# Attention probabilities turned by VectorE block transposes and a DRAM scratch instead of by TensorE

## The chip, the core and the metric

The kernel is one program on one core of a Trainium2 chip. The metric is the device time of one execution in microseconds (us), lower is better. The engines are named as the profile names them: PE is TensorE (PEld its weight loads), DVE is VectorE, ACT is ScalarE, POOL is GpSimd, SP is SyncE, which here only issues DMAs.

## The reference, cut to what matters

The reference is one decoder layer in float32: latent self-attention, a cross-attention, and a mixture of experts, each added to the stream `x`. The change touches only the first part:

```python
c_kv = _lin(hidden_states, W_DKV_w, W_DKV_b)
k = _lin(c_kv, W_UK_w, W_UK_b).reshape(b, s, H, D)
v = _lin(c_kv, W_UV_w, W_UV_b).reshape(b, s, H, D)
c_q = _lin(hidden_states, W_DQ_w, W_DQ_b)
q = _lin(c_q, W_UQ_w, W_UQ_b).reshape(b, s, H, D)
...
scores = jnp.einsum('bqhd,bkhd->bhqk', q, k) * scale
probs = jax.nn.softmax(scores, axis=-1)
attn = jnp.einsum('bhqk,bkhd->bqhd', probs, v).reshape(b, s, H * D)
output = _lin(attn, W_O_w, W_O_b)
```

There are 4 sequences of 512 tokens, 16 heads, a latent `c_kv` of 128 and a latent `c_q` of 384 features.

## The kernel before

Products of float32 accuracy are made from two parts: each operand is kept as a high part (`fp32r`, written by ACT with `copy`) and a low part (the rest, written by DVE with `low`), and `mm3` issues three matmuls of 512 columns (lines 268, 269, 270 of the kernel before) for one product. The kernel folds the heads' weights: `fold` makes `m_sb` (query and key weights) and `n_sb` (value and output weights) for each head, so that a unit of attention works on the latents `cqT`, `ckvT` and `ckv` alone.

A **unit** is one head of one sequence; there are 64. A **lap** is 8 units (two heads); the middle laps are a hardware loop (`laps`). Every engine runs its own hand-written list `iteration(u, lap)`, and the order of these lists, with semaphores between the engines, is all that sets the order of work. One iteration u works on several units at once, in four quarters s = 0 to 3, one for each tile of 128 query rows:

- PE: the scores of unit u+1, tile s (3 matmuls, banks 0 and 1); four 128x128 transposes of the softmax tile s of unit u (line 1303, banks 2 and 3); the query product of unit u+2 (9 matmuls, bank 4, in quarters 0 and 2); one quarter of the value product of unit u-1 (3 matmuls, bank 5); and in quarters 1 and 3 an output product (6 matmuls, banks 6 and 7). That is 45 matmuls and 16 transposes a unit. Four units of each lap but the last also have a fold in quarter 3.
- DVE: for each tile the row maximum of the scores (line 956), the reciprocal of the row sum (line 945), the low part of the transposed tile (`pT`, line 898); once a unit the low part of the query product (`qT`), of the value product (`mixT`), and two adds of output tiles into `resid` (line 983).
- ACT: for each tile the exponential (line 730) and the high part of the transposed tile (`pT`, line 683); once a unit the high parts of `qT` and `mixT`.
- POOL: for each tile the normalisation `probs = probs * rowinv` (line 596).
- SP: in each lap two loads of a head's weights (`pack`) and 7 or 8 stores of zeros (256 KB each, line 526).

So a probability tile goes exponential (ACT), reciprocal (DVE), normalisation (POOL), transposes (PE), high part (ACT), low part (DVE), value product (PE).

## Time and profile before

| what | us |
|---|---|
| median of 3 runs | 1568.42 (1567.51 to 1571.18) |
| span of the profiled execution, first to last instruction | 1565.2 |
| first scores of the attention units to the last output product | 92 to 935 |

The span is that of one execution under the profiler. What the median has beyond it, 3.2 us, lies around the instructions. The views of the page list busy time by engine and by group of instructions; busy times of matmuls overlap one another, since each is recorded for longer than the step from one to the next.

### The profile page before, as it was taken

How to read it: one execution, taken by the hardware profiler on the slowest of the kernel's cores; microseconds unless marked ns; L12 is line 12 of the kernel's file. 1: busy time of each engine (PE TensorE's matmuls, PEld its weight loads, DVE VectorE, ACT ScalarE, POOL GpSimd, SP SyncE). 2: the span in 40 equal slices, each digit the busy share in tenths (PEclk: the TensorE clock that was granted, in tenths of full speed). 3: DMA queues.
4: the chain of work that ended last, by engine and by line, in shares of the span. 5: the costliest groups of instructions: out<-in, count | busy, mean ns of one | idle time of the engine just before them, and what ended most of it. 6: DMA issues, size and time to landing. Idle time of an engine off the chain costs nothing.

```text
span 1565.2 us, 24752 instructions
## 1 busy us (share of the span) xinstructions
PE 1480.8 (95%) x7820; PEld 1254.2 (80%) x7821; DVE 888.5 (57%) x1825; ACT 678.5 (43%) x1426; POOL 605.7 (39%) x449
## 2 busy tenths in 40 slices
PE   5889999999999999999999987898999999999996
PEld 4768888888888878888888875778899888888995
DVE  5646666666666666666666667755533232323554
ACT  3345455554554554545545544433323444434221
POOL 0045454444544544545444661102452222331332
PEclk9999999999999999999999998997999999999998
DMA  4000202001002020010020000012451443342453
GB/s 165 16 1 7 78 1 70 16 0 69 15 2 82 0 69 15 0 69 15 0 69 1 23 26 13 1 56 83 155 196 55 165 142 136 123 179 84 147 161 108
DMA packets 39819, 102.20 MB, mean 65 GB/s; under 512 B 5760, under 2 KB 5760, under 8 KB 38368
## 3 DMA queue, kind: packets, MB, share of 16 engines
q1 hardware_dynamic: 24368, 48.54, 9.2%
q0 software_dynamic: 10080, 42.61, 7.8%
q10 hardware_dynamic: 5328, 10.49, 1.8%
q8 instruction: 26, 0.43, 0.1%
q14 instruction: 17, 0.14, 0.0%
HBM read 56.53 MB, written 36.70 MB: 60 GB/s over the span
## 4 chain that ended last, share of the span: by engine, by line
PE 72%; DMA 7%; DVE 7%; ACT 6%; issue 4%; POOL 1%; ACTq 1%; DVEq 0%; POOLq 0%; SPq 0%
PE bank L268 20%; PE bank L270 19%; PE bank L269 19%; PE bank L1303 6%; DMA picked<-sorted_rows,choice_row 4%; DMA rows<-sorted_rows 3%; DVE qT L901 2%; PE bank L1439 1%; ACT qT L735 1%; PE bank L1231 1%; ACT probs L730 1%; PE bank L1403 1%; PE bank L1224 1%; PE bank L1228 1%; DVE xnT L898 1%
## 5 line engine op out<-in xcount | busy, mean ns | idle before, releaser
L596 POOL TENSOR_SCALAR probs<-probs,rowinv 128x512 f32<-128x512 f32 x256 | 400.7, 1565 | 441.3 <-DVE rowinv L945 439.3
L683 ACT ACTIVATE pT<-bank 128x512 fp32r<-128x512 f32 x272 | 162.4, 598 | 364.1 <-PE bank L1303 354.9
L898 DVE SCALAR_TENSOR_TENSOR pT<-bank,pT 128x512 fp32r<-128x512 f32 x272 | 186.8, 687 | 63.6 <-ACT pT L683 63.5
L956 DVE TENSOR_REDUCE negmax<-bank 128x1 f32<-128x512 f32 x256 | 174.7, 682 | 60.2 <-PE bank L270 60.1
L730 ACT ACTIVATE probs<-bank,negmax 128x512 f32<-128x512 f32 x256 | 175.4, 685 | 36.2 <-DVE negmax L956 36.2
L268 PE MATMUL bank<-ew,xT 128*128 128x352 f32 (+1 forms) x544 | 182.3, 335 | 1.8 <-DVE xT L898 1.5
L270 PE MATMUL bank<-ew,xT 128*128 128x352 f32 (+1 forms) x544 | 176.5, 324 | 0.0
L269 PE MATMUL bank<-ew,xT 128*128 128x352 f32 (+1 forms) x544 | 176.2, 324 | 0.0
L1303 PEld LDWEIGHTS bank<-ident,probs 128*128 128x128 f32 x1024 | 127.6, 140 | 34.3
L1303 PE MATMUL bank<-ident,probs 128*128 128x128 f32 x1024 | 153.5, 272 | 0.0
L983 DVE TENSOR_TENSOR resid<-resid,bank 128x512 f32<-128x512 f32 x128 | 88.0, 688 | 95.3 <-PE bank L270 95.3
L632 POOL TENSOR_TENSOR ew<-ew_raw,ew 128x1408 f32 (+5 forms) x29 | 65.0, 2266 | 191.6 <-ACT ew L683 191.6
L268 PE MATMUL bank<-pT,ckv 128*128 128x512 f32 x256 | 116.5, 455 | 2.8 <-DVE mixT L898 2.8
L1173 DVE TENSOR_TENSOR hid<-silu_g,bank 128x352 f32<-128x352 f32 x68 | 35.4, 521 | 135.8 <-ACT silu_g L817 135.8
L268 PEld LDWEIGHTS bank<-ew,xT 128*128 128x128 f32 x544 | 103.3, 190 | 4.2 <-DVE xT L898 2.3
L268 PE MATMUL bank<-ckvT,qT 128*128 128x512 f32 x256 | 101.6, 397 | 5.2 <-DVE qT L901 5.0
L269 PEld LDWEIGHTS bank<-ew,xT 128*128 128x128 f32 x544 | 103.6, 190 | 0.0
L270 PEld LDWEIGHTS bank<-ew,xT 128*128 128x128 f32 x544 | 103.0, 189 | 0.0
L270 PE MATMUL bank<-ckvT,qT 128*128 128x512 f32 x256 | 101.4, 396 | 0.0
L269 PE MATMUL bank<-pT,ckv 128*128 128x512 f32 x256 | 101.1, 395 | 0.0
L270 PE MATMUL bank<-pT,ckv 128*128 128x512 f32 x256 | 101.0, 395 | 0.0
L268 PE MATMUL bank<-n_sb,mixT 128*128 (+1 forms) x256 | 101.0, 395 | 0.0
(198 smaller groups left out, 3113.0 us busy)
## 6 DMA issues: line engine op xcount, KB each, us to landing
sorted_rows<-zero_rows SPq DMA_DIRECT2D x56, 256.0 KB, 3.6
ew_raw<-gate_up_w POOLq DMA_DIRECT2D x10, 1408.0 KB, 6.1
pack<-heads_w SPq DMA_DIRECT2D x16, 576.0 KB, 4.1
rows<-sorted_rows SPq DMA_DIRECT2D x36, 256.0 KB
sorted_rows<-y_out ACTq DMA_DIRECT2D x36, 256.0 KB, 2.1
rows<-xn SPq DMA_DIRECT2D x32, 256.0 KB
ew_raw<-down_w POOLq DMA_DIRECT2D x20, 256.0 KB, 6.6
resid<-x SPq DMA_DIRECT2D x4, 1024.0 KB, 10.9
```

Of the source, the lines that this page charges most:

```text
L268: pe.matmul(acc, lhs[1], rhs[0], start=first, stop=False)
L269: pe.matmul(acc, lhs[0], rhs[1], start=False, stop=False)
L270: return pe.matmul(acc, lhs[0], rhs[0], start=False, stop=final)
L596: pool.tensor_scalar(probs[:, s, :], probs[:, s, :], rowinv[:, n % 8:n % 8 + 1], None, ALU.mult).then_inc(probs_ready, 1)
L632: op = pool.tensor_tensor(ew[0:rws, pos % 2, 1, c0:c1], ew_raw[0:rws, c0:c1], f32(ew[0:rws, pos % 2, 0, c0:c1]), ALU.subtract)
L683: return act.activation(dst, src, ACT.Copy, scale=scale)
L730: act.activation(probs[:, s, :], bank[s % 2][:], ACT.Exp, bias=negmax[:, n % 8:n % 8 + 1], accum_out=rowsum[:, n % 8:n % 8 + 1]).then_inc( ...
L898: return dve.scalar_tensor_tensor(dst, src, scale, f32(hi), ALU.mult, ALU.subtract)
L956: dve.tensor_reduce(negmax[:, n % 8:n % 8 + 1], bank[s % 2][:], AX.X, ALU.max, negate=True).then_inc(negmax_ready, 1)
L983: dve.tensor_tensor(resid[:, t, :], resid[:, t, :], bank[6 + m % 2][:], ALU.add).then_inc(out_added, 1)
L1173: dve.tensor_tensor(hid[:], silu_g[:], bank[1][:, 0:EH], ALU.mult).then_inc(hid_ready, 1)
L1303: op = pe.transpose(bank[2 + s % 2][:, k * P:(k + 1) * P], probs[:, s, k * P:(k + 1) * P], ident[:])
```

## The change

In the middle of the attention stage the softmax tiles no longer go through PE.

- DVE turns each normalised tile with `dve.transpose`, which transposes 32x32 blocks, into a new buffer `blocks` (`flip`). To have the rows come out in order, the columns of `cqT` are stored in a permuted order (`tokens` in `latent`).
- SP stores `blocks` to a DRAM scratch `flip_dram` (two DMAs of 512 KB a unit, rows of 1 KB) and loads it back, with the blocks in their places, into the low half of `pT` (four DMAs of 256 KB a unit, 32 partitions and rows of 2 KB each). The loads of a unit wait until both stores have landed and until the value product two units earlier is done.
- ACT makes the high part of the whole `pT` of a unit in one instruction (128x2048), POOL the low part in one instruction, in place (line 637 of the kernel after). ACT takes over the normalisation of tiles 2 and 3; POOL keeps tiles 0 and 1.
- The value product now works on unit u-2 (before: u-1), in quarters 1 to 3, and the output product on unit u-3, three matmuls in each quarter, into four banks (2, 3, 6, 7) that collect two units. There is one iteration more at the end.
- The single counter `att_*` is split into counters for queries, values and folds; the zero stores and the weight loads are put between the new DMAs, one zero store a unit.

The core of the diff:

```diff
+    flip_dram = nc.dram_tensor("flipped_probs", [RING, P, P // BLK, 2, QT * 2 * BLK], F32, kind="Internal").ap()
...
+        blocks = sb("blocks", [P, 2, P // BLK, QT, 2 * BLK], F32, mid)
...
+                def store(h):
+                    sp.wait_ge(flipped, QT * n + 2 * h + 2 + lap * (QT * LAP))
+                    sp.dma_start(flip_dram[n % RING, :, :, h, :],
+                                 blocks[:, h].rearrange("p b c f -> p b (c f)")).then_inc(flip_stored[n % 2][h], 16)
+
+                if has(n):
+                    store(0)
+                if has(u):
+                    for h in range(2):
+                        sp.wait_ge(flip_stored[u % 2][h], slot_wait(u, lap, 16))
+                    hold(sp, v_product, u - 1 + lap * LAP)
+                    for k in range(P // BLK):
...
+                    sp.dma_start(sorted_dram[bass.ds(i * P, P), :], zero_rows[:]).then_inc(zeroed, 16)
+                if has(n):
+                    store(1)
...
+                if has(u - 1):
+                    part = pT[:, (u - 1) % 2]
+                    pool.wait_ge(flip_high, u + lap * LAP)
+                    pool.tensor_tensor(part[:, 1, :], f32(part[:, 1, :]), f32(part[:, 0, :]),
+                                       ALU.subtract).then_inc(flip_low, 1)
...
-                    if has(u):
-                        act.wait_ge(att_product, split_no("T", u, s, lap))
-                        copy(pT[:, u % 2, 0, :, s * P:(s + 1) * P],
-                             bank[2 + s % 2][:].rearrange("p (k c) -> p k c", k=QT)).then_inc(att_high, 1)
...
+                    if s == 2 and has(u - 1):
+                        act.wait_ge(flip_loaded[(u - 1) % 2], slot_wait(u - 1, lap, 16 * (P // BLK)))
+                        copy(pT[:, (u - 1) % 2, 0, :], f32(pT[:, (u - 1) % 2, 1, :])).then_inc(flip_high, 1)
...
+                def flip(n):
+                    unit, s = n // QT, n % QT
+                    h = s // 2
+                    if s < 2:
+                        dve.wait_ge(probs_pool, 2 * unit + s + 1 + 2 * LAP * lap)
+                    else:
+                        dve.wait_ge(probs_act, 2 * unit + s - 1 + 2 * LAP * lap)
+                    if unit and s % 2 == 0:
+                        dve.wait_ge(flip_stored[(unit - 1) % 2][h], slot_wait(unit - 1, lap, 16))
+                    dve.transpose(blocks[:, h, :, :, BLK * (s % 2):BLK * (s % 2 + 1)].rearrange("p b c j -> p c b j"),
+                                  probs[:, s, :]).then_inc(flipped, 1)
...
-                    if has(u):
-                        dve.wait_ge(att_high, split_no("T", u, s, lap))
-                        low(pT[:, u % 2, 1, :, s * P:(s + 1) * P], bank[2 + s % 2][:].rearrange("p (k c) -> p k c", k=QT),
-                            pT[:, u % 2, 0, :, s * P:(s + 1) * P]).then_inc(att_split, 1)
...
+                    if has((n - 2) // QT):
+                        flip(n - 2)
...
+                    if has(q) and s == 0:
+                        if q:
+                            pe.wait_ge(q_split, q + units_done)
+                        if fold_of(u - 1):
+                            pe.wait_ge(f_split, fold_no(u - 1, lap))
...
+                        query(0)
+                        query(1)
...
-                        for k in range(QT):
-                            op = pe.transpose(bank[2 + s % 2][:, k * P:(k + 1) * P], probs[:, s, k * P:(k + 1) * P], ident[:])
-                        op.then_inc(att_product, 1)
```

On **PE**, a quarter with a query product before, in the middle of the stage (`ckvT,qT` are scores, `ident,probs` the transposes, `cqT,m_sb` the query product):

```order
L268 MATMUL bank<-ckvT,qT 128x512 [waits exp_done]
L269 MATMUL bank<-ckvT,qT 128x512
L270 MATMUL bank<-ckvT,qT 128x512
L1299 REGISTER_ALU
L1301 REGISTER_ALU [waits probs_ready]
L1303 MATMUL bank<-ident,probs 128x128 [waits att_split]
L1303 MATMUL bank<-ident,probs 128x128 x3
L268 MATMUL bank<-cqT,m_sb 128x512 [waits att_split]
```

And the first quarter of an iteration now:

```order
L282 MATMUL bank<-ckvT,qT 128x512 [waits exp_done]
L283 MATMUL bank<-ckvT,qT 128x512
L284 MATMUL bank<-ckvT,qT 128x512
L282 MATMUL bank<-cqT,m_sb 128x512 [waits q_split]
L283 MATMUL bank<-cqT,m_sb 128x512
L284 MATMUL bank<-cqT,m_sb 128x512
L282 MATMUL bank<-cqT,m_sb 128x512
L283 MATMUL bank<-cqT,m_sb 128x512
L284 MATMUL bank<-cqT,m_sb 128x512
L282 MATMUL bank<-n_sb,mixT 128x512 [waits v_split]
```

The transposes are gone, and the query product and the first output product (`n_sb,mixT`) stand right behind the scores.

On **ACT**, one unit before (`probs` is the exponential, `pT` the high part of a transposed tile):

```order
L683 ACTIVATE pT<-bank 128x4x128 [waits att_product]
L730 ACTIVATE probs,rowsum<-bank,negmax 128x512 [waits negmax_ready]
L683 ACTIVATE pT<-bank 128x4x128 [waits att_product]
L730 ACTIVATE probs,rowsum<-bank,negmax 128x512 [waits negmax_ready]
L683 ACTIVATE pT<-bank 128x4x128 [waits att_product]
L730 ACTIVATE probs,rowsum<-bank,negmax 128x512 [waits negmax_ready]
L735 ACTIVATE qT<-bank,qb_now 128x512 [waits att_product]
L683 ACTIVATE pT<-bank 128x4x128 [waits att_product]
L730 ACTIVATE probs,rowsum<-bank,negmax 128x512 [waits negmax_ready]
```

And one unit now (`probs<-probs,rowinv` is a normalisation), from the value part of one unit to that of the next:

```order
L725 ACTIVATE mixT<-bank 128x512 [waits v_product]
L769 ACTIVATE probs,rowsum<-bank,negmax 128x512 [waits flipped,negmax_ready]
L725 ACTIVATE probs<-probs,rowinv 128x512 [waits rowinv_ready]
L769 ACTIVATE probs,rowsum<-bank,negmax 128x512 [waits flipped,negmax_ready]
L789 ACTIVATE qT<-bank,qb_now 128x512 [waits q_product]
L769 ACTIVATE probs,rowsum<-bank,negmax 128x512 [waits flipped,negmax_ready]
L725 ACTIVATE pT<-pT 128x2048 [waits flip_loaded0]
L769 ACTIVATE probs,rowsum<-bank,negmax 128x512 [waits flipped,negmax_ready]
L725 ACTIVATE probs<-probs,rowinv 128x512 [waits rowinv_ready]
```

Four copies out of PSUM became one long copy that waits for a DMA, and it stands ahead of the exponential of tile 3, a normalisation and the next `mixT`.

On **SP**, one unit now, in a place where a weight load falls:

```order
L550 DMA pT<-flipped_probs 32x4x512 [waits v_product,flip_stored01,flip_stored00]
L550 DMA pT<-flipped_probs 32x4x512 x3
L518 DMA pack<-heads_w 128x1152 [waits refold_product]
L561 DMA sorted_rows<-zero_rows 128x512
L539 DMA flipped_probs<-blocks 512x1x256 [waits flipped] x2
```

Before, only the `pack` and the `zero_rows` rows stood there; the stores of the second half of one unit and of the first half of the next now follow each other, and the loads come behind them.

## Rows read from the trace of the kernel before

**Rows 1.** The page: busy time by engine (part 1), then the chain by line (part 4).

```profile
PE 1480.8 (95%) x7820; PEld 1254.2 (80%) x7821; DVE 888.5 (57%) x1825; ACT 678.5 (43%) x1426; POOL 605.7 (39%) x449
...
PE bank L268 20%; PE bank L270 19%; PE bank L269 19%; PE bank L1303 6%; DMA picked<-sorted_rows,choice_row 4%; DMA rows<-sorted_rows 3%; DVE qT L901 2%; PE bank L1439 1%; ACT qT L735 1%; PE bank L1231 1%; ACT probs L730 1%; PE bank L1403 1%; PE bank L1224 1%; PE bank L1228 1%; DVE xnT L898 1%
```

**Rows 2.** Windows: length, busy us (count) of each engine, clock, DMA share, GB/s.

```profile
455.00:560.00 105.00, 104.08 (x527) 84.86 (x526) 68.45 (x137) 53.32 (x117) 50.08 (x32) 1.00 0.09 31
```

**Rows 3.** Chain in order of time, 490 to 530 us: start, length, what.

```profile
505.40 0.44 PE bank L1303 x4
507.47 0.24 PE bank L269
```

**Rows 4.** Timeline of PE around one row of transposes: start, duration, engine, line.

```profile
505.00 0.40 PE L270 MATMUL bank<-ckvT,qT 128*128 128x512 f32 x1
505.24 0.60 PE L1303 MATMUL bank<-ident,probs 128*128 128x128 f32 x4
...
505.59 0.48 PE L268 MATMUL bank<-cqT,m_sb 128*128 128x512 f32 x1
...
505.91 0.40 PE L269 MATMUL bank<-cqT,m_sb 128*128 128x512 f32 x1
...
506.14 0.40 PE L270 MATMUL bank<-cqT,m_sb 128*128 128x512 f32 x1
```

**Rows 5.** Groups by form: line, engine, out<-in, count | busy us, mean ns | idle before.

```profile
L596 POOL TENSOR_SCALAR probs<-probs,rowinv 128x512 f32<-128x512 f32 x256 | 400.7, 1565 | 441.3 <-DVE rowinv L945 439.3
L898 DVE SCALAR_TENSOR_TENSOR pT<-bank,pT 128x512 fp32r<-128x512 f32 x272 | 186.8, 687 | 63.6 <-ACT pT L683 63.5
L730 ACT ACTIVATE probs<-bank,negmax 128x512 f32<-128x512 f32 x256 | 175.4, 685 | 36.2 <-DVE negmax L956 36.2
L956 DVE TENSOR_REDUCE negmax<-bank 128x1 f32<-128x512 f32 x256 | 174.7, 682 | 60.2 <-PE bank L270 60.1
L683 ACT ACTIVATE pT<-bank 128x512 fp32r<-128x512 f32 x272 | 162.4, 598 | 364.1 <-PE bank L1303 354.9 <-PE bank L1384 9.2
...
L683 ACT ACTIVATE mixT<-bank 128x512 fp32r<-128x512 f32 x64 | 37.9, 593 | 10.2 <-PE bank L270 10.1
...
L883 DVE TENSOR_SCALAR xn<-resid,moments,rstd 128x512 f32<-128x512 f32 x48 | 27.8, 627 | 6.5 <-POOL rstd L578 6.5
...
L632 POOL TENSOR_TENSOR ew<-ew_raw,ew 128x1408 f32 x8 | 25.8, 3221 | 191.3 <-ACT ew L683 191.3
...
L632 POOL TENSOR_TENSOR ew<-ew_raw,ew 128x1024 f32 x8 | 19.1, 2390 | 0.0
...
L683 ACT ACTIVATE ew<-ew_raw 128x1408 f32 x14 | 18.5, 1372 | 0.0
```

**Rows 6.** Timeline of one fold: its end on PE, its two parts.

```profile
571.79 1.03 PE L1228 MATMUL bank<-uvb,pack 128*128 x8
...
572.86 0.49 ACT L683 ACTIVATE m_sb<-bank 128x384 fp32r<-128x384 f32 x1 [0.57 <-PE bank L1228]
...
573.53 0.55 DVE L898 SCALAR_TENSOR_TENSOR m_sb<-bank,m_sb 128x384 fp32r<-128x384 f32 x1
```

**Rows 7.** DMA issues: out<-in, queue, count, KB each, median us to landing.

```profile
sorted_rows<-y_out ACTq DMA_DIRECT2D x36, 256.0 KB, 2.1
...
ctx_raw<-ctx_t SPq DMA_DIRECT2D x4, 512.0 KB, 4.3
```

**Rows 8.** Windows in which only one kind of transfer runs, columns as in rows 2.

```profile
12.00:16.00 4.00, 1.17 (x6) 1.20 (x7) 2.76 (x11) 0.00 (x0) 1.05 (x1) 1.00 1.05 388
...
578.00:580.00 2.00, 2.00 (x13) 1.65 (x12) 0.70 (x2) 0.60 (x2) 1.74 (x2) 1.00 1.05 405
```

**Rows 9.** Windows of the stage's first and last units, columns as in rows 2.

```profile
95.00:110.00 15.00, 11.45 (x49) 8.59 (x48) 8.63 (x19) 7.95 (x19) 9.66 (x7) 0.89 0.00 0
...
900.00:925.00 25.00, 22.15 (x110) 17.73 (x109) 14.71 (x26) 10.71 (x21) 18.28 (x12) 1.00 0.06 23
925.00:950.00 25.00, 18.97 (x83) 14.40 (x81) 18.41 (x38) 11.64 (x22) 9.72 (x7) 0.80 0.11 38
```

More of the change, by code:

```diff
@@ L426, in split_bank, with laps @@
         def split_bank(n):
-            return bank[2 + n % 2]
-        def laps(eng, iteration, before):
+            return bank[{1: 4, 2: 1}.get(n, 2 + n % 2)]
+        def laps(eng, iteration, before, loops=UNITS // LAP - 2):
             for u in range(-2, LAP):
                 iteration(u, 0)
-            with eng.Fori(0, UNITS // LAP - 2) as lap:
+            with eng.Fori(0, loops) as lap:
                 for u in range(LAP, 2 * LAP):
                     iteration(u, lap)
-            for u in range(UNITS - LAP, UNITS + 3):
+            for u in range((loops + 1) * LAP, UNITS + 4):
                 before.get(u, none)()
@@ L537, in _ @@
+            laps(sp, iteration, {}, loops=UNITS // LAP - 3)
+            sp.wait_ge(q_product, UNITS)
             sp.dma_start(qkw_raw[:], qk_w).then_inc(mixw_loaded, 16)
@@ L721, in iteration @@
                 for s in range(QT):
-                    if has(u):
-                        act.wait_ge(att_product, split_no("T", u, s, lap))
-                        copy(pT[:, u % 2, 0, :, s * P:(s + 1) * P],
-                             bank[2 + s % 2][:].rearrange("p (k c) -> p k c", k=QT)).then_inc(att_high, 1)
+                    if s == 0 and has(u - 3):
+                        w = u - 3
+                        act.wait_ge(v_product, w + 1 + lap * LAP)
+                        copy(mixT[:, w % 2, 0, :], bank[5][:]).then_inc(v_high, 1)
@@ L726, in iteration @@
                     if has(u + 1):
[L727 to L732 removed]
+                        exponent(s)
+                    if s == 0 and has(u):
+                        normalize(u, 3)
@@ L948, in iteration @@
                 tiles = lap * (QT * LAP)
-                q, v = u + 2, u - 1
+                q, w = u + 2, u - 3
+                def flip(n):
[9 more added lines that the diff above has]
+                                  probs[:, s, :]).then_inc(flipped, 1)
                 for s in range(QT):
                     n = QT * (u + 1) + s
+                    if s == 0 and has(w):
+                        dve.wait_ge(v_high, w + 1 + lap * LAP)
+                        low(mixT[:, w % 2, 1, :], bank[5][:], mixT[:, w % 2, 0, :]).then_inc(v_split, 1)
                     if has((n - 1) // QT):
@@ L977, in iteration @@
                         dve.tensor_copy(ob_row, bank[4][:]).then_inc(ob_ready, 1)
-                    if outs_of(u, s):
-                        bb, i = outs_of(u, s)
-                        m = QT * bb + i
-                        t = QT * (bb % B) + i
-                        dve.wait_ge(out_ready, m + 1 + lap * (QT * LAP // 2))
-                        dve.tensor_tensor(resid[:, t, :], resid[:, t, :], bank[6 + m % 2][:], ALU.add).then_inc(out_added, 1)
-                    if s == 3 and has(v):
-                        dve.wait_ge(att_high, split_no("V", v, 0, lap))
-                        low(mixT[:, v // 2 % 2, v % 2, 1, :], bank[5][:], mixT[:, v // 2 % 2, v % 2, 0, :]).then_inc(att_split, 1)
             def mixing_weights():
@@ new lines, in iteration @@
+                    if has(q) and s == 1:
+                        query(2).then_inc(q_product, 1)
+                    if has(w):
+                        bb, j = w // 2, w % 2
+                        if s == 0:
+                            pe.wait_ge(v_split, w + 1 + units_done)
+                        if j == 0:
+                            hold(pe, out_added, QT * (bb - 1) + s + 1 + lap * (QT * LAP // 2) if bb else 0)
+                        slot = (w // LAP + lap) % 2
+                        op = mm3(pe, bank[OUT_BANKS[s]][:], both(mixT[:, w % 2], slice(s * P, (s + 1) * P)),
+                                 (n_sb[:, slot, 0, j, :], n_sb[:, slot, 1, j, :]), j == 0, j == 1)
+                        if j:
+                            op.then_inc(out_ready, 1)
@@ L1318, in iteration @@
+                    if has(v) and s:
+                        if s == 1:
+                            pe.wait_ge(flip_low, v + 1 + units_done)
+                            hold(pe, v_split, v + units_done)
+                        for c in ((0,), (1, 2), (3,))[s - 1]:
+                            op = value(c)
+                        if s == QT - 1:
+                            op.then_inc(v_product, 1)
                     if s == 3 and fold_of(u):
```

207 lines of the change are left out of this document (104 added, 103 removed).

## The prediction

> **What bounds the kernel now.** Read the page's busy shares first: PE is busy 95% of the span, no other engine over 57%, and the chain that ended last runs for some 58% over the three matmul lines and for 6% over line 1303, the transposes [rows 1]. Then the middle of the attention stage alone. A window of 105 us holds one lap, 8 units with 4 folds: PE is busy for 104.1 of it at the full granted clock, DVE 68.5, ACT 53.3, POOL 50.1, and the DMA engines work a tenth of the time [rows 2]. Busy matmuls overlap, so the chain in order of time must say whether PE is really the path, and it does: it steps from matmul to matmul at 0.24 us and over each four transposes in 0.44 us [rows 3]. The timeline shows the same: normal steps are 0.23 us, and between the matmul at 505.00 and that at 505.91 lie two such steps and 0.45 us of transposes [rows 4]. A lap adds up so: 360 matmuls by 0.232 are 83.5 us, 32 rows of transposes by 0.44 are 14.1, and about 6 to 7 are left for four folds.
>
> **What PE gets rid of.** 256 rows of transposes by 0.44 us [rows 3] are 113 us, all on the path. Nothing is added on PE; a plain unit of 45 matmuls would take 10.44 us where it took 12.2. Whether PE reaches that depends on four others, unit by unit.
>
> **DVE** swaps four low parts of 0.687 [rows 5] for four block transposes. No row shows one. The nearest rows are the same shape in one pass: 0.627 from SBUF to SBUF and 0.687 [rows 5]; the slow end is two passes, 1.25. I take 0.69, since an element per lane and step is what every DVE row of this shape costs. DVE then stays at 68.5 / 8 = 8.6 us a unit, under 10.44; at 1.25 it has 10.8.
>
> The Trainium skill, page "VectorE: DVE Perf Modes", section "The three transpose paths", gives 311 ns for a 128x128 bf16 transpose by VectorE; a tile here is four of them, by that page 1.24 us as an estimate. No run here shows it yet; the rival on DVE below gives its time.
>
> **ACT** had 6.7 us a unit. It loses four copies (2.4), gains two normalisations (0.6 each, the SBUF-side price being unknown; 0.5 to 0.7) and one copy of 2048 columns. Copies of 512 and 1408 columns took 0.598 and 1.372 [rows 5], so 0.86 ns a column, and 1.92 for 2048. Sum 7.4: it fits, but in order. **POOL** had 6.3, loses two normalisations of 1.565 and gains a subtraction of 2048 columns: 2.390 and 3.221 for 1024 and 1408 [rows 5], 2.16 ns a column, so 4.61. Sum 7.7: it fits. Neither is on the path by its sum.
>
> **The DMA.** Fixed part: 256 KB alone land in 2.1 us [rows 7], of which 0.65 is their time at 405 GB/s [rows 8]: 1.45. A 512 KB store at that rate takes 1.3. The loads are the unknown, 1 MB a unit in pieces of 32 partitions, which no row shows. Fast end: 388 GB/s as while `resid` is loaded [rows 8], 2.7 us. Slow end: `ctx_raw`, the nearest row, since it too reads rows of 2 KB out of DRAM in a steady stage: 512 KB in 4.3 us [rows 7], 2.85 beyond the fixed part, so 5.7 us for 1 MB. I take 5.7. Stores in rows of 1 KB may cost double, 2.6 each. SP issues the loads when the value product two units back ends, behind the store of the next unit's first half. So they land after the iteration's start by 0.1 + 1.45 + 1.3 + 5.7 = 8.5 us; bounds 5.5 and 9.9.
>
> The Trainium skill, page "SBUF — State Buffer", section "Door 1: The DMA port swizzle", says that 32 partitions reach 8 of the 16 ports, about 218 GB/s. By it the loads would take 4.8 us and land at 7.7, and the sum below would be about 1496. No run here shows it yet.
>
> **The loop through ACT.** Let an iteration begin with its first scores. The scores of tile 2 are matmuls 25 to 27, done at 6.4 us; row maximum 0.68, exponential 0.69: 7.8. Behind it ACT waits for the loads, then copies 1.92, then comes the exponential of tile 3 (0.69), a normalisation (0.6) and the high part of `mixT` (0.59), then DVE's low part (0.69), and with hand-offs of 0.1 PE may start the next output product. From 7.8 that is 12.4; PE would come to it at step 54, 12.5 us. So without a late load this loop is just covered. In odd units an add more stands ahead of DVE's maximum of tile 2 and shows with some 0.6 us, an instruction of this shape [rows 5]. With the load at 8.5 every plain unit loses about 0.6 us, odd and even alike. POOL's subtraction then ends at 8.5 + 1.92 + 4.61 = 15.0; the value product that needs it comes at step 66, 15.3, and is covered.
>
> Of 64 units 28 carry a fold and 6 lie in the first and last iterations; 30 by 0.6 are 18 us. In a fold unit the fold itself gives the loads time, but a new wait appears: the query product now stands three steps behind the fold, and before it more than ten. A fold's end at 572.82 is followed by its high part and its low part, ending at 574.08 [rows 6]; three steps cover 0.7 of these 1.3 us, and ACT may still be at a normalisation. I take 0.9 (0.6 to 1.3): 28 by 0.9 is 25 us. Behind PE's wait stand the query product, the outputs and the next scores; behind SP's waits stand the zero stores and weight loads, for which nobody is in a hurry.
>
> **First and last units.** The path of a tile before its value product grows by a store (2.8), a load (4.2 to 7.2), the longer copy (1.3) and POOL's part less DVE's low part (3.9), 12 to 15 us. Some of it is covered at the end by 48 steps of older units, 11 us, and at the start by the scores of one more unit, 5. Before, PE was already idle there for 3.6 of 15 us at the start with a mean granted clock of 0.89, and idle 2.9 and 6.0 of 25 at the end, with 0.80 in the last window, so part of it at the lower level of 1.2 GHz [rows 9]. I add 10 us (4 to 18).
>
> **Sum.** -113 + 18 + 25 + 10 = -60: a span of 1565.2 - 60 = 1505, and with the 3.2 us by which the median lies above the span, 1508.
>
> **Rivals.**
> - *Forecast*, 1508: loads land at about 8.5 and each plain unit loses half a us or more. Chance 0.45.
> - *The loads are early* (fast end, 5.5): only the adds in odd units remain, 0.2 a unit on average. -113 + 6 + 25 + 10 = -72, so 1496; with folds and ends at their low bounds about 1475. For it speaks that the queue was nearly empty [rows 2]. Chance 0.22.
> - *The loads are late or the stores slow* (9.9): 2.0 us lost in each plain unit, 60 in all, and some 15 in the fold units. -113 + 60 + 25 + 15 + 10 = -3, so about 1565. Between this and the forecast lies a continuum; chance 0.14, half of it over 0.2% faster.
> - *The block transpose takes two passes*: DVE has 10.8 us of work in a 10.44 us unit, and in its order nothing to catch up with; units of about 11.4. -113 + 36 x 0.9 + 35 + 10 = -36, so 1532. Chance 0.05.
> - *The DMA queue becomes the bound, and the kernel is slower*: one queue carries loads, two stores, zeros and a quarter of a weight load a unit, and the loads of a unit wait until its second store has landed, which itself queues behind the loads before it. With 5.7 + 2 x 1.3 + 0.65 + 0.4 and a landing of 0.7 that cycle is 10.0 us, hidden; with stores of 2.6 and loads of 7.5 it is 14.5. It decides from the point where the loads land later than about 10 us. Each us beyond costs about 45 (30 plain units, half of the others): at 11 us 1611. Against it speaks 405 GB/s in the zero stores [rows 8]; for it, that none of these shapes has been seen. Chance 0.14.
>
> **How the numbers follow.** The likeliest is 1508. The range goes from 1472 (early loads, cheap ends) to 1578 (a little past the late loads); below it I leave 0.06, above it 0.12. About 0.2% is what a measurement here can tell from no change. Faster by more: 0.45 + 0.22 + 0.05 + 0.07 = 0.79. Within 0.2%: 0.05. Slower: 0.16.
>
> **What would show it.** Right: no transposes of `probs` on PE; PE's steps still 0.23 us; a lap of about 96 us; block transposes near 0.69; the 2048-column copy near 1.9 and the subtraction near 4.6; PE's idle time named after the split of a fold, about 25 us, and after `mixT`, about 18; ACT's long copy waiting for a DMA. Wrong: PE's idle time at the value product, after POOL (the subtraction is longer than 5); DVE busy over 10 us a unit; SP waiting long for its own stores; a granted clock below full in the middle laps.

## The result, and the profile after

The changed kernel took 1549.4 us (median of 4 runs, 1545.6 to 1552.1) against 1568.0 for the kernel before: a ratio of 0.988, 95% interval 0.9855 to 0.9905. So it is faster, by 18.6 us, and the forecast was 1508: the direction was right and the time lies in the range, but two thirds of the gain that was worked out did not come. The profiled execution spans 1547.6 us against 1565.2. The comparison below is between these two spans, 17.6 us apart.

The page first: busy time by engine, the chain by line, the groups of the new work (line, engine, operation, out<-in, count | busy us, mean ns | idle before and releaser), and the new loads (KB each, median us to landing).

```profile
PE 1391.3 (90%) x6796; PEld 1155.9 (75%) x6797; DVE 874.5 (57%) x1825; ACT 729.1 (47%) x1362; POOL 697.7 (45%) x385
...
PE bank L282 16%; PE bank L284 15%; PE bank L283 15%; DMA pT<-flipped_probs 8%; DMA rows<-sorted_rows 3%; SPq L550 2%; DMA flipped_probs<-blocks 2%; DMA picked<-sorted_rows,choice_row 2%; PE bank L1511 2%; ACT probs L725 1%; DVE blocks L1015 1%; ACT probs L769 1%; ACT ew L725 1%; PE bank L1475 1%; PE bank L1293 1%
...
L637 POOL TENSOR_TENSOR pT<-pT 128x2048 fp32r<-128x2048 f32 x64 | 293.6, 4587 | 128.6 <-ACT pT L725 126.9
...
L1015 DVE STREAM_TRANSPOSE blocks<-probs 128x512 f32<-128x512 f32 x256 | 179.5, 701 | 2.0 <-POOL probs L628 2.0
...
L725 ACT ACTIVATE pT<-pT 128x2048 fp32r<-128x2048 f32 x64 | 122.2, 1910 | 34.1 <-DMA pT<-flipped_probs 33.9
...
pT<-flipped_probs SPq DMA_DIRECT2D x256, 256.0 KB, 6.1
```

PE is busy 90% of the span instead of 95% [rows 1]; its transposes are gone from the chain, and 8% of it now runs over the loads of `pT`. The new operations have the sizes that were taken for them: block transpose 701 ns (0.69 us taken), long copy 1910 (1.92), subtraction 4587 (4.61). So the prices of the instructions are not what failed.

Where the time went is read by three landmarks on PE, the same instructions in both kernels: the bias matmul of the first fold of kind M (query and key weights) among the attention units (unit 4) and of the last (unit 53), and the first product of `pT` and `xnT` in the next stage, the cross-attention, which the kernel calls mixing. The rows are one line's records: count, shortest/median/longest ns, first and last start in us; first two of before, then two of after.

```profile
L1226 PE MATMUL bank<-uqb,pack x28: 169/210/250, 152.9 to 795.6; 128*128 x24, 128*128 128x1 f32 x4
L268 PE MATMUL bank<-pT,xnT x64: 387/395/775, 954.9 to 1055.7; 128*128 128x512 f32 x64
```

```profile
L1291 PE MATMUL bank<-uqb,pack x28: 169/210/250, 159.9 to 760.1; 128*128 x24, 128*128 128x1 f32 x4
L282 PE MATMUL bank<-pT,xnT x64: 387/393/774, 938.4 to 1039.2; 128*128 128x512 f32 x64
```

| stretch | before | after | difference | transposes taken out (1.76 us a unit) | so other costs | predicted |
|---|---|---|---|---|---|---|
| start, to unit 4's fold (5 units) | 152.9 | 159.9 | +7.0 | -8.8 | +15.8 | |
| laps, unit 4 to unit 53 (49 units) | 642.7 | 600.2 | -42.5 | -86.2 | +43.7 | 24 x 0.6 + 25 x 0.9 = 36.9 |
| drain, to the first mixing product (10 units) | 159.3 | 178.3 | +19.0 | -17.6 | +36.6 | |
| both ends together | | | | | +52.4 | 10 + 6 x 0.6 + 3 x 0.9 = 16.3 |
| rest | 610.3 | 609.2 | -1.1 | | | 0 |

The laps cost about what was forecast, 7 us more. The two ends cost 36 us more, and that is nearly the whole miss of 42.

Not all of the start belongs to the change. In this profile the first scores begin at 95.46 us and in that of the kernel before at 91.84: PE's steps between 25.9 and 29.3 us, long before the attention units, are 0.43 us instead of 0.23. In e7_zeros_late and e8_all below, whose code up to there is the same, the first scores begin at 92.0 and 92.5. So 3.6 of the 15.8 us lie ahead of the units, and why those steps are longer is not settled. From the first scores on, PE is idle for 13.5 us up to unit 4's fold where it was 3.9 before, and that is most of the other 12.2.

In the laps, a window of 105 us as in [rows 2], then the whole start; of the second also the row of before (columns as in rows 2).

```profile
455.00:560.00 105.00, 97.22 (x424) 76.28 (x423) 71.73 (x149) 62.70 (x116) 64.96 (x26) 1.00 0.80 205
...
92.00:150.00 58.00, 42.88 (x156) 30.88 (x156) 32.72 (x68) 31.44 (x61) 27.84 (x13) 0.91 0.57 153
```

```profile
92.00:150.00 58.00, 54.26 (x262) 43.18 (x262) 37.11 (x75) 31.97 (x73) 33.54 (x22) 0.97 0.00 1
```

In the laps PE went from 104.1 busy us of 105 to 97.2; 424 instructions where there were 527, transposes included. At the start it is busy 42.9 of 58 us where it was 54.3, at a mean granted clock of 0.91. Its first value product there, in the timelines of before and of after, begins 20.1 and 32.7 us behind the first scores:

```profile
111.92 0.39 PE L268 MATMUL bank<-pT,ckv 128*128 128x512 f32 x1
```

```profile
128.17 0.79 PE L282 MATMUL bank<-pT,ckv 128*128 128x512 f32 x1 [1.74 <-POOL pT L637]
```

PE's waits name whom it waits for (engine, tile, line, releaser: us in all, times, longest), over the whole run and, for comparison with the experiments, between 250 and 750 us:

```profile
PE bank L282 <- DVE mixT L953: 53.8, 36, 13.2
PE bank L282 <- DVE n_sb L953: 15.9, 14, 2.3
...
PE bank L282 <- ACT probs L769: 8.8, 7, 2.1
...
PE bank L282 <- DVE m_sb L953: 7.1, 14, 0.6
```

```profile
PE bank L282 <- DVE mixT L953: 19.2, 20, 1.8
PE bank L282 <- DVE n_sb L953: 10.6, 10, 1.2
PE bank L282 <- DVE m_sb L953: 5.5, 11, 0.5
```

The fold waits (`n_sb` and `m_sb`) are 23.0 us where 25 were forecast. The waits for `mixT` are 53.8 where 18 were, and more than half of them lie outside the laps (23.3 inside). The waits for exp (`probs`) all lie in the start.

The drain in windows, before and after (columns as in rows 2):

```profile
795.57:954.89 159.32, 149.75 (x728) 120.87 (x727) 105.83 (x212) 76.72 (x162) 86.30 (x58) 0.96 0.05 16
```

```profile
760.08:938.43 178.35, 142.12 (x570) 109.14 (x569) 102.71 (x211) 86.61 (x152) 109.01 (x50) 0.89 0.55 142
```

PE is idle for 36.2 us instead of 9.6: 26.7 of the 36.6 us are waits. Without its 17.6 us of transposes its busy time should fall from 149.8 to 132.1; it is 142.1. But for three matmuls that now lie behind the landmark, these 10 us are slower steps, at a mean granted clock of 0.89 instead of 0.96.

The longest wait, 13.22 us, is here: PE's timeline, then the chain of waits through it (start, length, what).

```profile
889.87 0.80 PE L282 MATMUL bank<-n_sb,mixT 128*128 128x512 f32 x1 [13.22 <-DVE mixT L953]
```

```profile
871.17 6.68 DMA flipped_probs<-blocks
...
879.19 0.43 SPq L550
...
881.09 6.43 DMA ctx_raw<-ctx_t
887.54 1.06 ACT ctxT L725
888.60 0.49 ACT mixT L725
889.12 0.70 DVE mixT L953
889.87 0.80 PE bank L282
890.66 0.43 PE bank L283
...
893.20 0.23 PE bank L283
```

Read it backwards. PE waits for DVE's half of `mixT` of unit 61, DVE for ACT's half, and ACT had done the work that stands ahead of it in its list: the first copies of the next stage (`mixing_weights`, called ahead of iteration 64), which wait for `ctx_raw`. That load leaves SP at 881.1, behind the last loads of `pT`, which wait for their own store. And after this wait PE's clock is granted at its lower level, 1.2 GHz (0.52 between 889.8 and 893.2 us): a step takes 0.43 us for some 3 us, then 0.23.

In the laps the late loads do show through ACT's list, as forecast. ACT's timeline of one unit without a fold, and PE's next output product:

```profile
501.57 1.92 ACT L725 ACTIVATE pT<-pT 128x2048 fp32r<-128x2048 f32 x1 [1.48 <-DMA pT<-flipped_probs]
...
504.05 0.71 ACT L725 ACTIVATE probs<-probs,rowinv 128x512 f32<-128x512 f32 x1
504.67 0.58 ACT L725 ACTIVATE mixT<-bank 128x512 fp32r<-128x512 f32 x1
```

```profile
506.21 0.50 PE L282 MATMUL bank<-n_sb,mixT 128*128 x1 [1.61 <-DVE mixT L953]
```

SP had issued these loads so (start, length, count):

```profile
491.39 0.52 SPq L539 DMA_DIRECT2D flipped_probs<-blocks  x1
492.28 2.28 SPq L550 DMA_DIRECT2D pT<-flipped_probs  x4
```

The iteration had begun at 491.25, so the loads were in at 10.3 us, not 8.5; ACT loses 1.48 and PE 1.61. From the late copy to PE's product it is 4.6 us, the 4.6 of the prediction's loop (7.8 to 12.4).

This unit is no exception in its loads: over the 41 iterations that begin between 250 and 750 us they land 7.6 to 10.6 us after the first scores, median 9.7. But it is in its wait. ACT's copy in the next iteration, which began at 502.35, stands so, with no wait ahead of it:

```profile
512.74 1.91 ACT L725 ACTIVATE pT<-pT 128x2048 fp32r<-128x2048 f32 x1
```

PE's wait of 1.61 us lies early in that iteration and shifts all that follows it, so ACT comes to the copy only 10.4 us after the first scores, when the loads are in. A late load therefore costs time only in every other unit: the four iterations of a lap that wait for `mixT` wait some 0.4, 1.4, 0.4 and 1.7 us. The two long waits are the ones ahead of which ACT stood waiting for the loads; the two short ones come without a late load, from ACT's list alone.

### The profile page after: what moved, and what is told of

Same layout as the page of the kernel before. It is cut to its first block, busy times and chain, and to the rows that moved or that the text cites. A ratio compares the mean times of both kernels' runs of the same rounds, so it can differ in the third digit from the quotient of the medians.

```text
span 1547.6 us, 22535 instructions
## 1 busy us (share of the span) xinstructions
PE 1391.3 (90%) x6796; PEld 1155.9 (75%) x6797; DVE 874.5 (57%) x1825; ACT 729.1 (47%) x1362; POOL 697.7 (45%) x385
## 4 chain that ended last, share of the span: by engine, by line
PE 52%; DMA 17%; DVE 10%; ACT 9%; issue 6%; SPq 3%; POOL 1%; ACTq 1%; DVEq 0%; POOLq 0%
PE bank L282 16%; PE bank L284 15%; PE bank L283 15%; DMA pT<-flipped_probs 8%; DMA rows<-sorted_rows 3%; SPq L550 2%; DMA flipped_probs<-blocks 2%; DMA picked<-sorted_rows,choice_row 2%; PE bank L1511 2%; ACT probs L725 1%; DVE blocks L1015 1%; ACT probs L769 1%; ACT ew L725 1%; PE bank L1475 1%; PE bank L1293 1%
## 5 line engine op out<-in xcount | busy, mean ns | idle before, releaser
L637 POOL TENSOR_TENSOR pT<-pT 128x2048 fp32r<-128x2048 f32 x64 | 293.6, 4587 | 128.6 <-ACT pT L725 126.9
L628 POOL TENSOR_SCALAR probs<-probs,rowinv 128x512 f32<-128x512 f32 x128 | 200.6, 1568 | 191.8 <-DVE rowinv L1000 191.7
L1015 DVE STREAM_TRANSPOSE blocks<-probs 128x512 f32<-128x512 f32 x256 | 179.5, 701 | 2.0 <-POOL probs L628 2.0
L283 PE MATMUL bank<-ew,xT 128*128 128x352 f32 (+1 forms) x544 | 176.1, 324 | 0.0
L282 PE MATMUL bank<-n_sb,mixT 128*128 (+1 forms) x256 | 107.0, 418 | 53.8 <-DVE mixT L953 53.8
L725 ACT ACTIVATE pT<-pT 128x2048 fp32r<-128x2048 f32 x64 | 122.2, 1910 | 34.1 <-DMA pT<-flipped_probs 33.9
L282 PE MATMUL bank<-ckvT,qT 128*128 128x512 f32 x256 | 109.1, 426 | 10.4 <-ACT probs L769 8.8
L725 ACT ACTIVATE probs<-probs,rowinv 128x512 f32<-128x512 f32 x144 | 102.6, 714 | 16.6 <-DVE rowinv L1080 15.8
L282 PEld LDWEIGHTS bank<-n_sb,mixT 128*128 128x128 f32 x256 | 49.2, 192 | 78.9 <-DVE mixT L953 40.3
L872 ACT ACTIVATE silu_g<-bank 128x352 f32<-128x352 f32 x68 | 31.5, 464 | 154.4 <-PE bank L284 154.4
L282 PE MATMUL bank<-pT,ckv 128*128 128x512 f32 x256 | 102.5, 400 | 1.7 <-POOL pT L637 1.7
L283 PE MATMUL bank<-n_sb,mixT 128*128 (+1 forms) x256 | 103.1, 403 | 0.0
L284 PE MATMUL bank<-n_sb,mixT 128*128 (+1 forms) x256 | 102.6, 401 | 0.0
```

The costliest lines, as they stand in the source:

```text
L282: pe.matmul(acc, lhs[1], rhs[0], start=first, stop=False)
L283: pe.matmul(acc, lhs[0], rhs[1], start=False, stop=False)
L284: return pe.matmul(acc, lhs[0], rhs[0], start=False, stop=final)
L628: pool.tensor_scalar(probs[:, s, :], probs[:, s, :], rowinv[:, n % 8:n % 8 + 1], None, ALU.mult).then_inc(probs_pool, 1)
L637: pool.tensor_tensor(part[:, 1, :], f32(part[:, 1, :]), f32(part[:, 0, :]), ALU.subtract).then_inc(flip_low, 1)
L725: return act.activation(dst, src, ACT.Copy, scale=scale)
```

## The experiments

Each run has its kernel before beside it on the same chip, and ratios are to that. The stretches of the table are read from each kernel's own profile in the same way; two kernels with the same code in a stretch differ there by about 3 us (in the start by up to 8, with the granted clock between 92 and 150 us from 0.85 to 0.97).

| kernel | median us | ratio, 95% interval | start | laps | drain |
|---|---|---|---|---|---|
| before | 1568.0 | | 152.9 | 642.7 | 159.3 |
| changed | 1549.4 | 0.988 (0.9855 to 0.9905) | 159.9 | 600.2 | 178.3 |
| e1_ctx_early | 1545.7 | 0.9843 (0.9807 to 0.988) | 163.2 | 603.5 | 170.5 |
| e2_act_order | 1538.9 | 0.9822 (0.9793 to 0.985) | 164.2 | 591.7 | 173.1 |
| e3_value_early | 1577.1 | 1.0043 (1.0024 to 1.0061) | 165.4 | 634.8 | 172.7 |
| e4_turns_back | 1633.0 | 1.0411 (1.038 to 1.0443) | 164.9 | 666.4 | 192.2 |
| e5_fold_early | 1521.7 | 0.9706 (0.9669 to 0.9742) | 160.3 | 575.3 | 176.1 |
| e6_ends | 1513.4 | 0.9658 (0.9632 to 0.9685) | 160.3 | 578.1 | 163.5 |
| e7_zeros_late | 1538.9 | 0.9803 (0.9765 to 0.984) | 157.9 | 592.4 | 177.2 |
| e8_all | 1504.4 | 0.9599 (0.9574 to 0.9624) | 153.7 | 570.9 | 163.4 |
| e9_value_pe | 1561.6 | 0.997 (0.9951 to 0.9988) | 160.4 | 612.1 | 177.0 |
| e10_loads_first | 1500.0 | 0.9578 (0.9555 to 0.96) | 152.2 | 573.9 | 163.1 |
| e11_hooks_late | 1497.4 | 0.9551 (0.9533 to 0.957) | 160.6 | 573.9 | 158.4 |
| e12_both | 1497.3 | 0.9559 (0.9545 to 0.9573) | 152.6 | 575.6 | 158.5 |

**The price of the removed transposes: e4_turns_back.**

```
                             hold(pe, v_split, v + units_done)
+                            for i in range(QT * QT):
+                                k = i % QT
+                                pe.transpose(bank[5][:, k * P:(k + 1) * P], ident[:], ident[:])
```

> One edit: PE does 16 transposes of the identity again per unit, as many and as large as the kernel before did of the probabilities, into the value's bank just ahead of the value product; nothing reads them, all else is as in the changed kernel. Theory (the price of the removed step is right, what was mis-sized are the waits that came in its place): PE bounds the laps, each unit costs 4 x 0.44 = 1.76 us more, 113 us over 64 units: 1650 to 1665. Rival (the laps are no longer bound by PE but by a loop of ACT, DVE and the trip, in which PE's waits of some 7 us a lap lie): the transposes fill these waits first, 56 us of the 113 vanish, 1600 to 1612. A price of 0.30 for a row of transposes, with the rest as in the theory, would give 1626.

It took 1633, between the two expectations. The laps grew by 66.2 us over 49 units, 1.35 a unit instead of 1.76. PE's waits between 250 and 750 us say why:

```profile
PE bank L282 <- DVE n_sb L953: 10.4, 10, 1.2
...
PE bank L282 <- DVE mixT L953: 1.2, 3, 0.5
```

The fold waits stand as they were; those for `mixT` are nearly gone, because the transposes now fill them. They were 19.2 us in 500 us of 12.25 a unit, 0.47 a unit, and 1.35 + 0.47 is 1.82. Without that sum the price can be read in the four iterations of a lap in which neither kernel waits for `mixT` (units 4 to 7 of a lap, counted from 0): they are 1.73 to 1.77 us longer in e4. So the price of 1.76 was right, and it comes in full where PE has no wait for `mixT`; a quarter of what is removed in the laps comes back as that wait.

**The wait for mixT: e2_act_order.** In ACT's iteration:

```
                         copy(mixT[:, w % 2, 0, :], bank[5][:]).then_inc(v_high, 1)
+                    if s == 0 and has(u):
+                        normalize(u, 2)
...
-                    if s == 3 and has(u + 1):
-                        normalize(u + 1, 2)
```

> One edit: on ACT the normalisation of query block 2 (0.71 us) goes from ahead of the mixT copy to behind it. Theory (the laps): PE waits for mixT 26 times, 23.7 us in all, between 245 and 850 us, because ACT reaches its copy late, with 0.71 us of normalisation just ahead; each wait of about 0.9 us shrinks by up to 0.71, some 3.2 us a lap, 20 to 26 us over the run: 1523 to 1530. Rival (the trip through DRAM): what holds ACT is its wait for the loads of pT, and the normalisation placed later makes the transpose of block 2, the store and so the next loads later by the same 0.7 us, which comes back to the mixT copy: under 8 us gained, 1541 to 1550.

It took 1538.9, a gain of 10 us against the changed kernel where the theory wanted 20 to 26 and the rival under 8. The waits for `mixT` fell from 20 to 11 and from 19.2 to 13.3 us, while ACT's wait for the loads rose from 14.5 to 21.4 (PE, then ACT, 250 to 750 us):

```profile
PE bank L282 <- DVE mixT L953: 13.3, 11, 1.8
```

```profile
ACT pT L725 <- DMA pT<-flipped_probs: 21.4, 16, 2.4
```

Both are in part right. The shorter list ahead of the copy takes away the short waits, those without a late load. The 11 that remain average 1.2 us, and ahead of each ACT had waited for the loads; with a faster PE it waits for them 16 times instead of 11.

**The loads: e7_zeros_late.** Of each store of zeros on SP only 8 rows stay in the laps:

```
-                    sp.dma_start(sorted_dram[bass.ds(i * P, P), :], zero_rows[:]).then_inc(zeroed, 16)
+                    sp.dma_start(sorted_dram[bass.ds(i * P, 8), :], zero_rows[0:8, :]).then_inc(zeroed, 16)
...
+            for i in range(UNITS - LAP):
+                sp.dma_start(sorted_dram[i * P + 8:(i + 1) * P, :], zero_rows[8:P, :]).then_inc(zeroed, 16)
```

> The changed kernel with one edit: of the 56 stores of zeros (256 KB each) that stand in the laps behind the loads of pT, 8 rows in 128 remain; the other 120 rows are written after the context loads, in the mixing stage, where the DMA engines were idle. Theory (the trip through DRAM): the loads land late because the zeros are 256 KB of the 1.8 MB that every unit moves; without them the loads take 6.1 us less some 15%, ACT's waits for them (14.5 us between 250 and 750 us) nearly vanish, and with them those of PE's waits for mixT that stand behind a late pT copy, about a third of 19.2 us: 8 to 12 us gained over the run, 1537 to 1542. Rival (ACT's and DVE's own order, not the trip): the waits for mixT stay, under 3 us gained, 1546 to 1552.

1538.9, a gain of 10.5, in the theory's range. But in the profiles 3.5 us of the difference lie ahead of the first scores, where nothing was edited; the laps give 7.8. ACT's wait for the loads and PE's for `mixT`, 250 to 750 us:

```profile
ACT pT L728 <- DMA pT<-flipped_probs: 8.4, 10, 1.0
```

```profile
PE bank L282 <- DVE mixT L956: 13.1, 20, 1.1
```

ACT waits 8.4 us instead of 14.5, PE 13.1 instead of 19.2: the same 6.1 in both. So "the loads are late and cost through ACT" is shown, though ACT's waits do not nearly vanish as the theory had it. The 256 KB of zeros a unit cost 0.16 us a unit in the laps (7.8 us in 49 units); the prediction had counted them as work for which nobody is in a hurry.

**The fold: e5_fold_early** (on top of e2_act_order). On PE the block `if s == 3 and fold_of(u)` moves from behind the value product to just behind the scores of step 3.

> The kernel e2_act_order with one more edit: on PE the fold stands at the start of step 3, behind the scores, instead of at its end, behind the output and the value product; on ACT its copy then follows exp of block 3 at once. Theory (the laps): the query waits for DVE's half of the fold because PE has only one step of scores (0.7 us) between the fold and the query; 1.4 us more are given, so the waits of 1.1 us for n_sb and 0.5 us for m_sb go: 14 x 1.1 + 14 x 0.5 = 23 us against e2_act_order's 1539, less what ACT's late exp of block 3 keeps: 1516 to 1526. Rival (ACT's list sets the fold's copy, not PE): ACT does not get to the copy earlier than after exp of block 3, the waits stay near what they are, under 6 us gained: 1533 to 1540.

1521.7, 17 us less than e2_act_order, as expected; the laps give 16.4 of them. Of 17.8 us of fold waits in 500 us one kind is left, and the loads of `pack` begin to show (0.9 us):

```profile
PE bank L282 <- DVE n_sb L953: 4.7, 5, 1.5
```

So most of the 0.9 us of each fold unit was a matter of where PE's own list puts the fold, and not a price of the trip through DRAM.

**A miss: e3_value_early and e9_value_pe.** e3 moves the value products to steps 1 and 2 and, on ACT, the `mixT` copy from the next iteration's start to step 2, ahead of the `pT` copy (DVE's half to step 3). e9 is PE's part of it alone (these lines, and the count behind the last value product).

```
-                        for c in ((0,), (1, 2), (3,))[s - 1]:
+                        for c in ((0, 1), (2, 3), ())[s - 1]:
```

> One part: the four value products go to steps 1 and 2 (two and two) instead of steps 1, 2, 2, 3; ACT copies mixT in step 2 ahead of its long pT copy, and DVE splits it in step 3, about 3 us before the output product reads it. Theory (the laps): the waits for mixT (23.7 us between 245 and 850 us, 4 us a lap) go wholly, and the slot of pT comes free 1.4 us earlier, so the loads too: 28 to 33 us gained, 1516 to 1521. The fold waits (18.8 us in the same stretch) stay. Rival (ACT's list only passes the delay on): pT's copy starts 0.6 us later and exp of block 3 with it, so PE waits for probs and for the subtraction instead: under 10 us gained, 1539 to 1549.

> Half of e3_value_early, which was 28 us slower than the changed kernel: the value products go to steps 1 and 2 on PE, but ACT's copy and DVE's half of mixT stay where the changed kernel has them, at the start of the next iteration. Theory (ACT's list): what cost time in e3_value_early was ACT's copy of mixT standing ahead of its long pT copy, where it waits for PE (22.6 us in 39 waits between 250 and 750 us) and delays pT and POOL's subtraction; without it the time is that of the changed kernel, 1543 to 1553, and PE's waits for mixT stay near 19 us. Rival (the value products themselves come too early): PE needs the subtraction 0.5 to 1.4 us sooner and waits for POOL again (21.8 us in e3_value_early): 1562 to 1580.

e3 took 1577.1, 28 us more than the changed kernel where 28 to 33 less were expected. PE no longer waits for `mixT`; instead (PE, then ACT, 250 to 750 us):

```profile
PE bank L282 <- DVE n_sb L953: 23.6, 10, 2.7
PE bank L282 <- POOL pT L637: 21.8, 18, 1.6
```

```profile
ACT mixT L725 <- PE bank L284: 22.6, 39, 0.6
```

ACT now stands at the `mixT` copy until PE has finished the value product, 0.58 us in each unit, and the long copy, exp of block 3, the fold's copy and POOL's subtraction all stand behind it. e9, without that, took 1561.6: 12 us more than the changed kernel, just under the rival's range. POOL is not waited for, so the rival's mechanism is out; but the waits grew all the same:

```profile
PE bank L282 <- DVE mixT L953: 25.6, 20, 2.4
PE bank L282 <- DVE n_sb L953: 16.1, 11, 1.9
```

Twenty waits as before, but 1.28 us instead of 0.96 each. What ACT's `mixT` copy follows is not the value product; it is exp of block 3, which follows PE's scores of block 3. The value product of step 3 was PE's work in the shadow of that chain, and e9 takes 0.69 us of it away. That reading fits the rows; no run tried it by itself.

**The drain: e1_ctx_early, e6_ends, e11_hooks_late.** e1 issues the weights and the first context on SP ahead of the loads of unit 63:

```
+            def load_mixing():
+                sp.wait_ge(q_product, UNITS)
+                sp.dma_start(qkw_raw[:], qk_w).then_inc(mixw_loaded, 16)
+                sp.dma_start(qkb[:], qk_b).then_inc(mixw_loaded, 16)
+                load_ctx(0)
+            laps(sp, iteration, {UNITS - 1: load_mixing}, loops=UNITS // LAP - 3)
```

> One edit: SP issues the loads of the cross-attention weights and of the first context (qkw_raw, qkb, ctx_raw, 0.77 MB) before the pT loads of unit 63 instead of behind them. Theory (the drain): the 13.22 us in which PE waits at 889.87 us of the changed kernel are ACT's list, in which the copies of qkw and ctxT stand ahead of mixT of unit 61 and wait for these loads. Then mixT of unit 61 is copied at about 877 us, and value 63 starts when its own trip allows: loads landed at about 885, plus the copy of 1.91, plus the subtraction of 4.5, at about 891 instead of 903.8; 10 to 13 us are gained, 1537 to 1540 us. Rival 1 (the last unit's own trip through DRAM holds the drain): the wait moves to pT, under 3 us gained, 1546 to 1549. Rival 2 (one DMA queue): the 0.77 MB ahead of the last four pT loads make them land 3 to 4 us later, so that half is lost again, 1542 to 1545.

Its drain is 7.8 us shorter where 10 to 13 were expected; its median is only 3.7 lower, and in its profile start and laps, which the edit does not touch, came out 3.3 us longer each. PE's longest wait is halved. The chain through what is left of it:

```profile
888.81 0.80 PE L282 MATMUL bank<-n_sb,mixT 128*128 128x512 f32 x1 [6.66 <-DVE mixT L959]
```

```profile
884.66 3.50 DVE qkw L959
888.16 0.61 DVE mixT L959
```

DVE splits the next stage's weights (`qkw`) ahead of `mixT` in its list; ACT still waits there for the weights and the context as well, but only 0.96 and 0.52 us.

e6 adds to e5 this edit and, on ACT and DVE, the next stage's first scores behind `mixT` of unit 63 (`if s == 0 and u == UNITS + 2: first_scores()` behind the copy, instead of ahead of the iteration).

> The kernel e5_fold_early with two edits in the drain: the early context loads of e1_ctx_early, and on ACT and DVE the work on the next stage's first scores (two exps; two maxima and the statistics) behind the mixT copy of unit 63 instead of ahead of it. Theory (the drain): the first was worth 7.8 us from the last fold to the first product of the mixing stage (170.4 against 178.2), the second takes away the 4.4 us that PE waits for mixT at 915 us: 10 to 14 us faster than e5_fold_early. Rival: the next stage's own chain (scores, exp, turn) is what PE waits for afterwards, and with its exps behind mixT it ends no earlier: 5 to 8 us, the first edit alone.

The drain went from 176.1 to 163.5, 12.6 us; the median fell by 8.3, between the theory's 10 to 14 and the rival's 5 to 8. e11 (on e8_all, below) puts all three pieces of the next stage behind `mixT`, those of iterations 64 and 65 too:

> The kernel e8_all with one edit: ACT and DVE copy and split mixT of units 61 and 62 ahead of the next stage's weights, context and projection, as e8_all already does for unit 63. Theory (the drain's lists): PE's waits of 6.15 us at 844 and 2.16 us at 857 us in e8_all shrink by 2 us each; the value of unit 63 does not start sooner, because its own loads and subtraction set it (848.3 to 852.9), so 2 to 3 us are gained. Rival (the last unit's trip hides it all): under 1 us.

7 us, where 2 to 3 were expected; the drain is 5.0 shorter. Against the expectation the value of unit 63 does start sooner, 128.7 us after the last fold of kind M instead of 134.0, so it was not its own trip alone that set it. The two waits named are shorter, 3.50 us instead of 6.15 and 1.41 instead of 2.16; the first of them:

```profile
839.54 0.51 PE L282 MATMUL bank<-n_sb,mixT 128*128 128x512 f32 x1 [3.50 <-DVE mixT L964]
```

In sum 7.8, then 4.8 more in e6 (if the first edit gives the same there), then 5.0: some 17 to 18 us of the drain's 36.6 were the order of ACT's, DVE's and SP's lists. PE's idle time says the same: 36.2 us in the changed kernel's drain, 19.1 in e11's, 9.6 before. The other half stayed in every version. By e11's window it is some 10 us of waits and some 5 of slower steps, at a mean clock of 0.94; no run took these away.

**Together: e8_all, e10_loads_first, e12_both.** e8 is e6 with the late zeros. e10 puts the loads of `pT` ahead of the store on SP; e12 is e10 and e11.

> The kernel e6_ends together with the late zeros of e7_zeros_late. Theory (the edits take away waits of their own kinds, and add): e6_ends less 5 to 12 us. Rival (they take away the same waits of PE): within 3 us of e6_ends.

> The kernel e8_all with one edit: SP issues the four loads of pT ahead of the store of the first half of the next unit's blocks instead of behind it. Theory (the trip): the loads leave about 0.6 us sooner and without 512 KB of store in the DMA queues ahead of them (1.3 us at 388 GB/s), so ACT's waits for them (15.8 us in 21 between 250 and 750 us) fall to under 6, and PE's waits for mixT from 8.1 to 4: 4 to 8 us less than e8_all. Rival: the slot of pT sets when the loads leave (SP waits for the value product 16 times), and the store now is behind them and the next loads wait for it: within 3 us of e8_all.

> The kernel e8_all with both edits, e10_loads_first and e11_hooks_late. Theory: the sum of the two, 6 to 11 us less than e8_all, 1494 to 1499. Rival: neither gives more than the spread of the runs, 1500 to 1508.

e8 took 1504.4, 9.0 less than e6, so the edits add, as the theory had it. e10 does what it was meant to: ACT's waits for the loads, 15.8 us in e8_all, are no longer among its first rows, and PE's for `mixT` fall from 8.1 to 3.3. But a new wait takes their place (PE, 250 to 750 us):

```profile
PE bank L1302 <- DMA pack<-heads_w: 6.5, 6, 1.2
...
PE bank L282 <- DVE mixT L964: 3.3, 8, 0.7
```

The fold now waits for its weights, which share the queue. e10's median is 4.4 us below e8_all, but its laps are not shorter, and e12 is no faster than e11; whether this edit gains anything is not settled. The fastest versions, e11 and e12, take 1497 us: some 4.5% less than the kernel before and 52 us less than the changed kernel, with the same trip through DRAM.

## Why the prediction was right or wrong

- **"What PE gets rid of", 113 us: right.** e4 puts the price back, 1.73 to 1.77 us in each unit in which PE does not wait for `mixT`, against 1.76.
- **DVE, ACT and POOL by their sums: right.** All three new prices are within 2%; the normalisation on ACT took 714 ns, just above its bounds of 0.5 to 0.7. The rival of the two-pass transpose is out: 701 ns. The Trainium skill, page "VectorE: DVE Perf Modes", section "The three transpose paths", by which a tile would take 1.24 us as an estimate, does not agree with that row; its figure is for bf16, and the measurement decides.
- **The DMA, landing at 8.5 us (5.5 to 9.9): too early.** It was 9.7 in the median and 10.3 in the unit shown. The sum had 0.1 us for handing over to the queue; there SP takes 0.52 us to issue the store and 2.28 for the four loads, some 2.7 us that no term held.
- **The loop through ACT: right in its length** (4.6 us from the late copy to PE), and right that a late load passes straight to PE. It was wrong that odd and even units lose alike: it is some 1.4 to 1.7 us and 0.4 in turn, and one of the waiting units has a fold. In the laps the waits for `mixT` come to 23.3 us where 14.4 were in the sum.
- **The fold, 25 us: right** in size (23.0) and in mechanism (e5).
- **"First and last units", 10 us (4 to 18): the step that failed.** The ends cost 52.4 us where 16.3 were in the sum, 36 of the 42 us by which the forecast missed; without the 3.6 us ahead of the first scores it is still 48.8. The step counted how much longer the way of a tile becomes, 12 to 15 us, and what covers it. The way was right: from the first scores to the first value product it is 12.6 us longer. The cover was not there. At the start PE had only scores and query products to do until then, and the scores wait for exp (8.8 us), so that nearly all of the longer way, 12.2 us, shows up as time. At the end the step looked at the tile alone and not at what stands behind it: the next stage's loads on SP, its copies on ACT and DVE, all in lists behind or ahead of the last units. That is some 17 us of the 36.6 (e1, e6, e11). The rest is waits and slower steps at a lower granted clock, and its cause was not tried.
- **The rivals.** The late loads (landing at 9.9) were to give about 1565 through the laps, 2 us in each plain unit. In the plain units they did land at 10.0 on average, yet ACT stood waiting for them in only 11 of the 41 units between 250 and 750 us (14.5 us in all): the wait that a late load causes on PE delays ACT in the next unit, so that the next load is in time. The slower ending by the DMA queue did not come, though the DMA engines were busy for 0.80 of the time in the laps. One of the prediction's sums is off: early loads with folds and ends at their low bounds add up to about 1482, not 1475.

The time landed between forecast and late loads, but mostly for a reason that neither had. With its lists in another order and most of the zeros moved behind the stage, the change gives some 70 us in e12, more than the 60 that were forecast.

## What to carry to other kernels

When a step is made longer in latency and cheaper in work, price the two ends of the loop by themselves: at the start ask what the bound engine has to do until the first late operand comes, and at the end look, on every engine and DMA queue, at what of the next stage stands ahead of or behind the last units. And where a new wait is about as long as one instruction, look at the in-order list of the engine that feeds it before blaming the transfer: moving one 0.71 us instruction and one fold in their lists gave 27 us here.

## What the runs showed of the hardware

SP needs 0.3 to 0.95 us to issue each of the loads of `pT`, 2.5 us in the median for four in a row; with seven transfers a unit the queue's own issuing is a term. Four such loads into 32 partitions each, together with the next stage's first loads, moved 262 GB/s between 880 and 886 us, in which the DMA engines were busy throughout (share 1.06) and PE's granted clock was 0.50. The Trainium skill, page "SBUF — State Buffer", section "Door 1: The DMA port swizzle", gives about 218 GB/s as the limit of one transfer into 32 partitions; the window holds several at once, so it can neither confirm nor refute that.
